# Reordered VectorE work in the down phases, and a last output tile in two column halves

### What is the reference?

```python
def attention(x, weight):                 # weight is the context
    xq = quant_dequant_act_1x128(x)       # one scale for each row and 128 columns
    wq = quant_dequant_weight_128x128(weight)
    return jnp.einsum('emk,enk->emn', xq, wq)

def ffn(x, W1, W2, W3):
    up_gate = jnp.einsum('bsd,hd->bsh', x, W1)
    up_lin = jnp.einsum('bsd,hd->bsh', x, W3)
    hidden = fwht(jax.nn.silu(up_gate) * up_lin)
    return jnp.einsum('bsh,dh->bsd', hidden, W2)

x = x + attention(layernorm(x), ctx_2048)
x = x + ffn(layernorm(x), W1, W2, W3)
```

### What was edited?

There are three edits. In the down phase of the first batch, two of the four products of the third tile move from hidden blocks 5 and 7 to blocks 7 and 9, and on VectorE the addition of product 8 now comes ahead of the statistics of the third tile, with the output tile 1 behind the addition of product 9. In the down phase of batch 1, output tile 0 is added before the context's maxima for batch 3 are taken. The last output tile of the last batch is computed in two halves of 256 columns, in two banks, each with its own 48 matmuls, addition and store.

```diff
--- before.py
+++ after.py
@@ -55,7 +55,7 @@
 
     SIDE = 2
 
-    FIRST_DOWN_MAIN = ((), (1, 3, 5, 7, 9, 11, 13, 15), (1, 3, 5, 7), ())
+    FIRST_DOWN_MAIN = ((), (1, 3, 5, 7, 9, 11, 13, 15), (1, 3, 7, 9), ())
     FIRST_DOWN_SIDE = ((), (8, 10, 12, 14), (), ())
     DOWN_MAIN = ((1, 4, 7, 10), (), (), ())
     G_FROM = 10
@@ -193,6 +193,7 @@
         zlo_stored = sem("zlo_stored")
         late_placed = sem("late_placed")
         out_ready = sem("out_ready")
+        half_out = sem("half_out")
         sc13_done = sem("sc13_done")
         w13_lo_done = sem("w13_lo_done")
         hid_done = sem("hid_done")
@@ -227,6 +228,7 @@
         g_ready = sem("g_ready")
         side_ready = sem("side_ready")
         down_ready = sem("down_ready")
+        half_ready = sem("half_ready")
 
         pool_step = sem("pool_step")
         cmax_done = sem("cmax_done")
@@ -385,10 +387,14 @@
                             load_ctx(b + 2)
                     for i in range(TI):
                         turn_z(b + 1, i)
-                for i in range(TI):
+                for i in range(TI if b + 1 < NB else TI - 1):
                     store(b, i)
+            for s in range(2):
+                sp.wait_ge(*((out_ready, NB * TI) if s else (half_out, 1)))
+                half = slice(s * (D // 2), (s + 1) * (D // 2))
+                sp.dma_start(out_rows[NB * S - P:NB * S, half], x_tile(NB - 1, TI - 1)[:, half]).then_inc(y_out[TI - 1], 16)
             for i in range(TI):
-                sp.wait_ge(y_out[i], 16 * NB)
+                sp.wait_ge(y_out[i], 16 * NB + (16 if i == TI - 1 else 0))
 
         @block.tensor
         def _(pe):
@@ -529,7 +535,7 @@
             def down_phase(b):
                 main, side = (FIRST_DOWN_MAIN, FIRST_DOWN_SIDE) if b == 0 else (DOWN_MAIN, ((),) * TI)
                 g, a = (0 if b == 0 else 2 * (HC - G_FROM)), 0
-                for i in range(TI):
+                for i in range(TI - 1 if b == NB - 1 else TI):
                     if b * TI + i >= 2:
                         pe.wait_ge(out_ready, b * TI + i - 1)
                     else:
@@ -555,6 +561,20 @@
                             a += 1
                     last.then_inc(down_ready, 1)
                 assert b + 1 == NB or g + a == NG
+
+            def last_tile():
+
+                pe.wait_ge(out_ready, NB * TI - 2)
+                for s, done in ((0, half_ready), (1, down_ready)):
+                    n = 0
+                    for c in range(HC):
+                        at = c * S + (TI - 1) * P
+                        for ht, k in ((h_hi, 0), (h_hi, 1), (h_lo, 0)):
+                            last = nc.tensor.matmul((ps_d[:, 1, 0:D // 2], ps_g[:, 0, 0:D // 2])[s], ht[:, at:at + P],
+                                                    cols(w2s_f16, (2 * c + k) * D + s * (D // 2), D // 2),
+                                                    start=n == 0, stop=n == 3 * HC - 1)
+                            n += 1
+                    last.then_inc(done, 1)
 
             pe.wait_ge(const_in, 32)
             pe.wait_ge(camax_done, TI)
@@ -613,6 +633,7 @@
             for b in range(NB):
                 gate_phase(b)
                 down_phase(b)
+            last_tile()
 
         @block.scalar
         def _(act):
@@ -1133,6 +1154,13 @@
                 nc.vector.scalar_tensor_tensor(out=y, in0=ps_d[:, i % 2, :], scalar=outmul[:, 0:1], in1=y,
                                                op0=ALU.mult, op1=ALU.add).then_inc(out_ready, 1)
 
+            def store_last():
+                for s, bank, ready, done in ((0, ps_d[:, 1, :], half_ready, half_out), (1, ps_g[:, 0, :], down_ready, out_ready)):
+                    dve.wait_ge(ready, 1 if s == 0 else NB * TI)
+                    y = x_tile(NB - 1, TI - 1)[:, s * (D // 2):(s + 1) * (D // 2)]
+                    nc.vector.scalar_tensor_tensor(out=y, in0=bank[:, 0:D // 2], scalar=outmul[:, 0:1], in1=y,
+                                                   op0=ALU.mult, op1=ALU.add).then_inc(done, 1)
+
 
             for i in range(TI):
                 context_max(0, i)
@@ -1255,12 +1283,13 @@
                     z_offset(1, 0)
             y_stats(1, 1)
             low_z(1, 0)
-            y_stats(1, 2)
-            store(0, 1)
             for g in range(8, 12):
                 add_product(1, g)
+                if g == 8:
+                    y_stats(1, 2)
                 if g == 9:
                     z_offset(1, 1)
+                    store(0, 1)
                 if g == 10:
                     z_offset(1, 2)
             y_stats(1, 3)
@@ -1312,11 +1341,13 @@
                         z_offset(b + 1, i)
                     for i in range(TI):
                         low_z(b + 1, i)
-                    if b + 2 < NB:
-                        for i in range(TI):
-                            context_max(b + 2, i)
-                for i in range(TI):
+                store(b, 0)
+                if b + 2 < NB:
+                    for i in range(TI):
+                        context_max(b + 2, i)
+                for i in range(1, TI if after else TI - 1):
                     store(b, i)
+            store_last()
 
 
 # ---- launch: one core; inputs and outputs as the reference has them ----
```

### Where does the old version spend its time?

How to read it: one execution, slowest core, us unless ns; L and a number is a source line. 1 busy time by engine, 2 the same in 40 slices (tenths; PEclk the granted TensorE clock), 3 DMA queues, 4 the chain that set the end, 5 groups by cost and what they waited for, 6 DMA issues and landing times.

```text
span 590.7 us, 7209 instructions
## 1 busy us (share of the span) xinstructions
PE 560.6 (95%) x2570; PEld 256.3 (43%) x2570; DVE 353.1 (60%) x822; ACT 208.8 (35%) x386; POOL 116.0 (20%) x105
## 2 busy tenths in 40 slices
PE   2886899999999999999999999999999999999997
PEld 1462344443333444444444444444444444444443
DVE  6888889889898467876752187867740122222101
ACT  1786777987645122332230012332130122222000
POOL 1666323213014034420000053410000000000000
PEclk9999999999999999999999999999999999999999
DMA  8899589998401331310012210100031000000000
GB/s 284 217 321 327 105 197 196 210 203 179 115 13 33 90 98 28 89 20 0 1 36 72 76 49 18 28 10 1 1 72 53 18 1 1 1 1 1 19 18 36
DMA packets 85171, 47.82 MB, mean 81 GB/s; under 512 B 65680, under 2 KB 72080, under 8 KB 84880
## 3 DMA queue, kind: packets, MB, share of 16 engines
q1 hardware_dynamic: 78944, 44.22, 29.8%
q10 hardware_dynamic: 6192, 3.15, 1.9%
HBM read 24.28 MB, written 7.34 MB: 54 GB/s over the span
## 4 chain that ended last, share of the span: by engine, by line
PE 72%; DVE 11%; DMA 5%; ACT 4%; issue 3%; SPq 2%; POOL 2%; ACTq 0%; POOLq 0%; DVEq 0%
PE ps_d L546 24%; PE ps_g L494 22%; PE ps_u L494 21%; DVE wn L1073 3%; DMA ring<-in_L_ffn_W_dram 2%; PE ps_x L474 2%; DVE x_sb L1007 1%; DMA qt_x<-qb 1%; DMA w<-in_L_ffn_W_dram 1%; SPq L301 1%; DVE h_lo L1093 1%; PE ps_g L409 1%; DVE ps_d L1086 1%; PE ps_u L439 1%; PE ps_d L400 1%
## 5 line engine op out<-in xcount | busy, mean ns | idle before, releaser
L494 PE MATMUL ps_g<-zt,w 128*128 128x512 f16 x768 | 176.2, 379 | 2.0 <-DMA w<-wn 1.0
L494 PE MATMUL ps_u<-zt,w 128*128 128x512 f16 x768 | 176.2, 379 | 0.8 <-DMA w<-wn 0.7
L546 PE MATMUL ps_d<-w2s,h_hi 128*128 128x512 f16 x512 | 152.3, 379 | 2.1 <-DVE x_sb L1133 1.3
L494 PEld LDWEIGHTS ps_g<-zt,w 128*128 128x128 f16 x768 | 74.8, 98 | 93.2 <-DMA w<-wn 2.6
L494 PEld LDWEIGHTS ps_u<-zt,w 128*128 128x128 f16 x768 | 74.8, 98 | 92.3 <-DMA w<-wn 2.3
L546 PE MATMUL ps_d<-w2s,h_lo 128*128 128x512 f16 x256 | 97.0, 379 | 0.0
L736 ACT CAST h_hi<-ps_d 128x512 f16<-128x512 f32 x64 | 37.3, 583 | 153.7 <-DVE ps_d L1086 153.6
L1086 DVE SCALAR_TENSOR_TENSOR ps_d<-hid,hid_sc,ps_u 128x512 f32<-128x512 f32 x64 | 48.1, 752 | 72.0 <-PE ps_u L494 59.4
L729 ACT ACTIVATE hid<-ps_g,silu_sc 128x512 f32<-128x512 f32 x64 | 43.7, 683 | 97.0 <-PE ps_g L494 97.0
L546 PEld LDWEIGHTS ps_d<-w2s,h_hi 128*128 128x128 f16 x512 | 49.3, 98 | 64.3 <-issue 5.2
L839 POOL TENSOR_TENSOR zb<-zb,mb 128x512 f32<-128x512 f32 x28 | 37.0, 1321 | 148.3 <-DVE mb L951 141.1
(11 more groups left out here) (114 smaller groups left out, 409.0 us busy)
## 6 DMA issues: line engine op xcount, KB each, us to landing
ring<-in_L_ffn_W_dram SPq DMA_DIRECT2D x32, 256.0 KB, 3.2
ctx_sb<-in_ctx_dram SPq DMA_DIRECT2D x16, 256.0 KB, 4.0
x_sb<-in_x_dram SPq DMA_DIRECT2D x16, 256.0 KB, 3.9
w<-in_L_ffn_W_dram SPq DMA_DIRECT2D x16, 256.0 KB, 6.6
out_dram<-x_sb SPq DMA_DIRECT2D x16, 256.0 KB, 2.0
w_mixed_dram<-w2s ACTq DMA_DIRECT2D x2, 1024.0 KB, 7.4
w_mixed_dram<-h_hi ACTq DMA_DIRECT2D x1, 1024.0 KB, 8.2
h_lo<-w_mixed_dram SPq DMA_DIRECT2D x1, 1024.0 KB, 7.6
```

The costliest lines, as they stand in the source:

```text
L494: last = nc.tensor.matmul(bank, w13[:, w, wt, j * P:(j + 1) * P], zt[:, z, :], start=n == 0, stop=n == 3 * KC - 1)
L546: last = nc.tensor.matmul(ps_d[:, i % 2, :], ht[:, at:at + P], cols(w2s_f16, (2 * c + s) * D, D), start=n == 0, stop=n == 3 * HC - 1)
```

### How fast was the old version?

| | before |
|---|---|
| time, median of 3 runs | 594.35 us (593.23 to 594.72) |
| profiled execution, its own time | 592.47 us |
| profiled execution, span | 590.7 us |
| granted TensorE clock | 0.996 of full speed |
| TensorE matmuls (PE) | 560.6 us busy, 95% of the span |
| TensorE weight loads (PEld) | 256.3 us busy, 43%, beside the matmuls |
| VectorE (DVE) | 353.1 us busy, 60% |
| ScalarE (ACT) | 208.8 us busy, 35% |
| GpSimd (POOL) | 116.0 us busy, 20% |
| down matmuls, line 546 | 768 of 128x512, 379 ns each; weight load 98 ns |
| output additions, line 1133 | 16 of 128x512, 748 ns each |
| output stores, line 320 | 16 of 256 KB, 2.0 us from issue to landing (median) |

### Faster or slower?

New time over old: 0.9944, so faster.

The changed kernel takes 590.73 us, the median of 7 runs (590.22 to 592.14), against 594.35 us for the median of 7 runs of the kernel before (592.62 to 596.1). The ratio is 0.9944, with a 95% interval of 0.9926 to 0.9962: 3.3 us less by the ratio (0.0056 times 594.35), 3.6 by the two medians.

The account below looks back on a forecast made before the run. TensorE was taken to bound the kernel where the change acts. The terms 1.5 + 1.5 + 0.35 + 0.2 gave about 3.5 us off 594.35, so 590.9 us, range 589.5 to 592.4.

Parts of the forecast that it names:

- The product in the first down phase: Third tile, first down phase: product idles 1.34 us for a VectorE addition, some 1.5 us late; wait should go.
- The output tile behind the maxima: Third tile, second batch: putting the output tile before VectorE's 2.37 us of context maxima removes TensorE's wait, again 1.5 us.
- The transposes for the next gate phase: After the first down phase: they shift by about 0.4 us and still land about 2 us before TensorE wants them.
- The last tile: 96 half-column matmuls take the same 10.4 us; last addition shrinks from 0.75 to about 0.4, transfer by 0.1 to 0.3.
- The way to the other side: Last tile: weight loads don't hide behind half the columns, adding 9.4 us, about 600.3 us; chance of slower 0.05.
- Matmuls without a gap except in two places: Down phases: TensorE's matmuls run gapless except at the third tile of the first down phase and of the second batch.

### Why was the prediction right?

The kernel became 3.3 us faster by the ratio (0.9944, 0.9926 to 0.9962), 594.35 to 590.73 us by the medians, because TensorE no longer stands idle in two places where it had waited for VectorE. The prediction was 590.9 us, 589.5 to 592.4, by this mechanism. Measured between landmarks of the two traces (the starts of the same output additions), the two places give 1.52 and 1.50 us; the shorter end of the kernel gives about 0.5.

- **The product in the first down phase** (predicted: 1.5 us late, all of it to be regained). Right. TensorE had 1.34 us of idle time ahead of that product and was 1.5 us late in all, since idle time is counted from the end of the matmul before, 0.16 us behind the place where the next could have started. The stretch from the first to the fourth output addition fell from 33.86 to 32.34 us. With this edit alone it was 32.35 us and the kernel took 592.01 us against 593.99, ratio 0.9972 (0.9957 to 0.9987). Either half of the edit would have brought most of it, by one trace of each: with the products later alone the stretch was 1.30 us shorter, with the additions earlier alone 1.12. Each by itself leaves TensorE late, by 0.20 us at the same product or by 0.39 us at the next one, since two additions have to be early enough for two products; together they leave nothing. The wait is the difference between the time at which the buffer comes free and the time at which TensorE asks for it, and either can be moved.

- **The output tile behind the maxima** (predicted: 1.5 us). Right. TensorE had stood idle for 1.32 us there, and the stretch from the fourth output addition of the first batch to the third of the next fell from 118.91 to 117.41 us. With this edit alone it was 117.42 us and the kernel took 592.69 us against 593.99, ratio 0.9979 (0.9965 to 0.9993). Nothing was paid later: the stretch from there to the last down phase is 220.97 us before, 220.98 after, and 220.97 with this edit alone, though the maxima of the next context come later in it.

- **The transposes for the next gate phase** (predicted: about 0.4 us later, still about 2 us early). The conclusion held, the 0.4 us did not. VectorE does the same work there in another order, with the same three idle times between (1.09, 0.44 and 3.49 us), and so ends at the same time: the last low half of z begins 26.14 us behind the first output addition before (198.30 - 172.16) and 26.15 us after (199.54 - 173.39). It ends at 200.23 us and the last transpose is issued at 200.27; a transpose lands 3.1 us from its issue (median), so by about 203.4 us. The first matmul of the gate phase starts at 205.53, 2.1 us later and without a wait:

```profile
205.53 2.75 PE L500 MATMUL ps_g<-zt,w 128*128 128x512 f16 x12
```

- **The last tile** (predicted: the same matmul time, 0.35 us from the addition, 0.1 to 0.3 from the transfer; 0.55 in all). The sum is close, its terms less so, and it is partly luck that they make up for one another. The short matmuls come every 109.3 ns (10.49 us for 96), where half of 216 is 108, and cost 0.13 us. The last addition took 0.48 us and not 0.4, which makes 0.27 us. The last store, with half the bytes, ended 0.3 to 0.4 us sooner (from issue to the printed end of the span 2.54 us with 256 KB, 2.17 with 128 KB; from issue to landing 2.0 and 1.7). Together about 0.5 us. With this edit alone the kernel took 593.31 us against 593.99, ratio 0.9992 (0.9979 to 1.0006): the size agrees, but by the times this part is not told from no change, and it rests on the traces. With the halves added apart but stored together the end, from the start of the last addition on, took 3.09 us against 2.68 with two stores and 3.32 before: the transfer's part was lost again.

- **The way to the other side** (weight loads that don't hide behind 256 columns, 9.4 us more). It did not happen: the rows of the last tile have weight loads of 0.10 us beside matmuls that come every 109.3 ns. By the page "TensorE: Matmul & The Clock Gate" of the Trainium skill, section "Back-to-back issue gap", the isolated gap at full clock is N / 2.4 + 2.5 ns, thus an estimate of 109.2 ns for 256 columns and 215.8 for 512. This trace agrees with both (109.3 and 216). The same section says that a stream of loads and matmuls runs at about 131 ns each with 512 columns; the 41.45 us for 192 of them, 216 ns each, do not agree, and the measurement decides.

- **Matmuls without a gap except in two places** (the reading that the prediction starts from). Too strong, though it cost nothing here. In the first tile of the first down phase two hidden blocks (six matmuls) take 1.60 us each time, and 1.29 later. These are pieces of the chain of the kernel before (start us, us):

```profile
165.93 1.47 PE ps_d L546 x6
167.40 0.13 issue
167.53 1.47 PE ps_d L546 x6
...
171.44 1.29 PE ps_d L546 x6
```

The view of waits has no entry for it. Ahead of the next such piece, which starts at 169.12 us, VectorE ends an addition into the folded weights `w2s` at 168.98, so a wait for these weights is likely, but not shown. The kernel after has the same (pieces of about 1.47 and 0.13 us from 162.35 us on), and the change does not touch it.

The three edits alone multiply to 0.9943 (0.9972 times 0.9979 times 0.9992) against 0.9944 for all. Each interval is about 0.0014 wide to either side, so this alone would not show a small interplay; but the stretches with one edit alone equal those with all three to 0.01 us (32.35 and 32.34, 117.42 and 117.41). What the span of one profiled execution showed, 2.3 us less, was too small by 1.23 us that came ahead of the changed code, where the first output addition began at 172.16 to 175.33 us over eight profiled executions. What made it vary was not tried.

### What carries over to other kernels?

When one engine is busy nearly all the time, look in its list of waits for the few idle times on another engine's queue, and at what stands in that queue ahead of the awaited instruction. Work with a later deadline can go behind it; here that cost nothing, and the idle time came back in full, as the unchanged distances between the next landmarks show. Moving the request later on the waiting engine did here nearly what moving the release earlier did (1.30 and 1.12 us), and no buffer in between was asked for sooner elsewhere. To judge gains of some 0.25% compare distances between landmarks within one trace: over the traces where nothing in it was changed, the stretch of 118.91 us lay between 118.84 and 118.92, while the start of the first output addition varied by 3.2 us. Such distances also show losses that the list of waits leaves out.

### What did the runs show of the hardware?

- Halving the last store from 256 to 128 KB shortened the time from its issue to the end of the span only from 2.54 to 2.17 us, and to its landing from 2.0 to 1.7 us. If the time grows evenly with the size, some 1.4 to 1.9 us of it don't depend on the size (an estimate from these two pairs). Size is not all: the store of the first half, 128 KB too, took 2.8 us from issue to landing (2.7 with the halves alone), with a fetch of instructions on the DMA engines at the time; why was not tried. The Trainium skill, page "DMA: Bandwidth & Descriptors", section "Anatomy of one DMA — SWDGE (gpsimd) path", gives for transfers that GpSimd issues a fixed cost of about 2.0 us and bytes at 436 GB/s, an estimate of 0.3 us for 128 KB. These stores are issued by SyncE: the 0.3 us between the two landings agree with the bytes' part, and the landings of 2.0 and 1.7 us are sooner than the 2.6 and 2.3 us that its figures would give (an estimate).
- A 128x256 addition from PSUM on VectorE took 483 to 484 ns, and a 128x512 one 748 ns: 265 ns for 256 columns and some 218 ns that don't shrink (483 less 265, an estimate from the two sizes). Cutting a last addition in halves brings less than half of it.
- Short matmuls of 256 columns with a new weight for each ran at 109.3 ns apart, 1.2% above half the distance of the long ones. The price of a split tile is small, 0.13 us for 96.
